# A Mamba-like mixer and a quantised FFN on eight cores: z half of W_in on raw tokens, state work beside its groups

## The chip, the cores and the metric

One Trainium2 chip, eight cores, one program. Each core owns 2048 of the 2 x 8192 tokens and one neighbour on either side (2050 columns); cores 0 to 3 hold one sequence, 4 to 7 the other. There is no communication: a core that needs the state of earlier tokens computes it from all tokens before its own, up to 48 chunks of 128. The time is the device time of the slowest core in microseconds (us), as the median of several executions.

## The reference, cut

```python
u  = layernorm(x)                                  # no weight
xn = (u - mean(u)) / sqrt(var(u) + 1e-5) * ln_g + ln_b
x_proj, z = split(xn @ W_in.T + b_in)              # 1024 -> 2 x 1024
z  = silu(z)
B  = x_proj @ W_B.T * dt.mean()                    # 16 states
x_mean = causal_conv(B, mean over D of A_bar**t)   # over all 8192 tokens
y  = (x_mean @ W_C.T + D_skip * x_proj) * z
x  = x + layernorm(y @ W_out.T + b_out + u)
h  = bit_linear(layernorm(x), w1)                  # int8 tokens, ternary weights, 4096
h  = silu(depthwise_conv3(h) + conv_b)
x  = x + layernorm(bit_linear(h, w2))
```

## The kernel before, in words

Every engine has a program of its own (`sync`, `tensor`, `vector`, `scalar`, `gpsimd`, L531, L709, L1063, L1553, L1858), an order written out by hand. `Signal` objects are semaphores: `.up(key)` marks a point, `wait_ge(*S.at(key))` waits for it. An instruction that waits holds back all that stands behind it on its engine.

Phase 1 (to `t_item`). Tokens are held transposed, channels on partitions, and each value as two bf16 parts (high in `f_xh`, low in `f_xl`), so that a product is three passes of eight 128-deep matmuls: 24. The z half has 40 groups: `GROUPS` is a list of pairs (mi, n), mi one of eight blocks of 128 output rows, n one of five blocks of 410 tokens (`TC`); the first 15 go through n with mi 0 to 2, the rest through mi 3 to 7. Group i is: 24 matmuls into PSUM bank i % 3 (L758), silu with b_in as bias on ScalarE (L1581), a store to DRAM (`s_sz`) by SyncE (L556). W_in's rows are loaded (`s_wr`), cast to the high part (`a_whi`) and subtracted to the low part (`v_wlo`).

Before the first group: dt, A_bar and its logs; M = W_B W_in from the natural W_in (L719, L724); then *runs* of 512 tokens (`RUNS`, NOWN = 5 of own ones and 12 of past ones). A run is loaded on POOL's queue (L1864), squared by ScalarE (`a_sq`, L1711), projected with M (16 states and a row of ones, L924) and its squares summed (L929) in four column bands of 32, copied by VectorE (`v_rawt`), and turned by `t_chunks` (L938). From the five own runs `v_cols` makes each token's scale and offset, `t_ab` (L946) spreads them over the partitions, and `v_norm` normalises the tokens: per block of 410 and per 128 channels two operations (L1390, L1392), ScalarE's cast (L1743) and the low part (L1396).

Beside the groups, by tables from group number to work: `AT_SQ` (squares), `AT_RUN` (one group later), `AT_CHUNKS` (one more) for the past runs; `AT_COLS` (`v_cols`, `v_u`); `AT_P` (p = A^t by Exp on ScalarE, L1595, from rows loaded by `sync`), `AT_G` one group later (`t_g`, L957: p against u, then `v_scan`), `AT_Q` (128 small Exps, L1609) and `AT_QM` one later (`t_q`, L970); `AT_TOEP`; `SPLIT_AT` (W_in's x half, times D_skip, into two parts). `AT_ABS` sums |w1| on ScalarE. ScalarE does silu(i) first in group i, then the extras; its waiting condition is `WI_T.at(i)`, group i's matmuls:

```python
e.wait_ge(*WI_T.at(i))
...
e.activation(sb_o.ap()[:, ...], ps[i % 3][:, 0:TC], AF.Silu, bias=vc("binz", mi)).then_inc(*WI_A.up("out", i))
...
if i in AT_SQ:
    a_sq(e, AT_SQ[i])
```

Phase 2: 40 *items* (`t_item`, L867; x half, 24 matmuls and one of 80 rows that adds x_mean W_C, gated on VectorE by `v_gate` with z read back), during which w1 is made ternary chunk by chunk (`g_cast`, `v_wtern`, `a_wsign`). Phase 3: W_out, the norms and the FFN, which the diff leaves as they are.

## Time and profile before

| | |
|---|---|
| median of the runs (3) | 1521.11 us (1520.61 to 1528.97) |
| profiled execution: span, first to last instruction | 1512.3 us on core 3 (cores: 1499.1 to 1512.3) |
| its own time apart from the span | not listed |
| busy TensorE / VectorE / ScalarE / GpSimd | 1272.4 / 873.4 / 815.7 / 288.2 us |
| DMA | 209.11 MB, 138 GB/s |
| chain that ended last, first parts | TensorE 38%, VectorE 22%, DMA 13%, issue 12%, ScalarE 8% |

Times in the profile are us from the span's start. PE is TensorE, PEld its weight loads, DVE VectorE, ACT ScalarE, POOL GpSimd, SP SyncE. "Idle before" is time in which the engine had nothing running, with what ended it. PEclk is TensorE's granted clock: 1.00 is 2.4 GHz, 0.50 is 1.2 GHz.

### The profile page before, as it was taken

The page shows a single profiled execution, that of the slowest core. Times are in us where ns is not written, and L with a number is a line of the kernel's source. Part 1 is how long each engine was busy: PE and PEld are TensorE (multiplying, and loading weights), DVE is VectorE, ACT ScalarE, POOL GpSimd, SP SyncE. Part 2 cuts the span into 40 slices and gives each one's busy share as a digit, 9 for nine tenths or more (in the row PEclk, how much of TensorE's full clock was granted, in tenths as well). Part 3 has the DMA queues.
Part 4 walks back from the last instruction along what each step waited for, and adds up shares of the span by engine and source line. Part 5 has one row for each costly group of instructions (what it writes and reads, how often), then busy time and mean ns, then how long its engine had stood idle before and what let it go on. Part 6 is the DMA issues. An engine that isn't in the chain of part 4 may idle for free.

```text
span 1512.3 us, 22583 instructions; the slowest of 8 cores (1499.1 to 1512.3 us)
## 1 busy us (share of the span) xinstructions
PE 1272.4 (84%) x6774; PEld 646.9 (43%) x6774; DVE 873.4 (58%) x1459; ACT 815.7 (54%) x1161; POOL 288.2 (19%) x609
## 2 busy tenths in 40 slices
PE   2685889978999799999988789658788888989977
PEld 0273344566544455554443344223243334445543
DVE  0157441543114454335677686759978888887872
ACT  1334544377895244343566463569846655665651
POOL 0000000000000122211222211258811112112101
PEclk9756889988999899999999899879999999999999
DMA  9734568677625677664543344265511011011012
GB/s 276 220 126 108 179 205 260 184 226 240 187 101 127 176 250 210 207 177 144 195 140 119 119 140 125 70 210 180 159 51 42 1 50 57 29 43 56 29 37 76
DMA packets 85892, 209.11 MB, mean 138 GB/s; under 512 B 16743, under 2 KB 45719, under 8 KB 83644
## 3 DMA queue, kind: packets, MB, share of 16 engines
q0 software_dynamic: 29680, 117.98, 24.9%
q1 hardware_dynamic: 56092, 89.69, 19.8%
q8 instruction: 56, 0.92, 0.2%
q14 instruction: 64, 0.52, 0.1%
HBM read 174.38 MB, written 33.26 MB: 137 GB/s over the span
## 4 chain that ended last, share of the span: by engine, by line
PE 38%; DVE 22%; DMA 13%; issue 12%; ACT 8%; SPq 3%; POOL 3%; DVEq 1%; ACTq 0%; POOLq 0%
PE psum L901 9%; PE psum L1058 6%; PE psum L882 6%; PE psum L1027 6%; PE psum L758 4%; DVE b_acc L1467 3%; DMA b_wca<-w_t 3%; DMA f_wr<-w_in_t 2%; DVE b_ha L1459 2%; DMA f_lab<-s_logat 2%; DMA f_xr<-x_rev_t 2%; DVE b_h L1518 2%; DVE b_ha L1456 2%; DVE b_hx L1456 2%; PE psum L929 2%
## 5 line engine op out<-in xcount | busy, mean ns | idle before, releaser
L1027 PE MATMUL psum<-b_xq,b_w1q 128*128 128x512 f16 (+2 forms) x1024 | 212.1, 353 | 47.9 <-DVE b_ev L1451 45.9
L1027 PEld LDWEIGHTS psum<-b_xq,b_w1q 128*128 128x128 fp8e4 x1024 | 97.0, 100 | 165.4 <-issue 100.6
L1058 PE MATMUL psum<-b_w2q,b_hqx 128*128 128x512 fp8e4 x512 | 131.5, 396 | 20.0 <-ACT b_w2q L1821 8.9
L1451 DVE TENSOR_TENSOR b_ev<-psum,b_rbc 128x512 f32<-128x512 f32 (+3 forms) x160 | 93.2, 585 | 60.9 <-PE psum L1027 29.2
L1058 PE MATMUL psum<-b_w2q,b_hq 128*128 128x512 fp8e4 x512 | 125.8, 388 | 1.2 <-DVE b_x2t L1549 1.2
L1467 DVE TENSOR_TENSOR b_acc<-b_acc,psum 128x384 f32<-128x384 f32 (+2 forms) x155 | 88.7, 572 | 12.1 <-ACT psum L1799 11.9
L1058 PEld LDWEIGHTS psum<-b_w2q,b_hqx 128*128 128x128 f16 x512 | 50.8, 100 | 82.3 <-issue 31.7
L1711 ACT ACTIVATE f_sq<-f_xr 128x2048 f32<-128x2048 f32 (+2 forms) x34 | 60.6, 1827 | 44.4 <-DMA f_xr<-x_rev_t 42.1
L758 PE MATMUL psum<-f_xh 128*128 128x410 bf16 x320 | 71.6, 373 | 12.9 <-ACT f_o L1581 12.9
L1058 PEld LDWEIGHTS psum<-b_w2q,b_hq 128*128 128x128 f16 x512 | 50.7, 100 | 60.0 <-issue 7.9
L1785 ACT ACTIVATE b_ha<-b_ev,c_cw 128x384 f32<-128x384 f32 (+2 forms) x80 | 50.3, 631 | 48.0 <-DVE b_ev L1451 21.3
L882 PE MATMUL psum<-f_xh,b_wxh 128*128 128x410 bf16 x320 | 64.7, 347 | 8.6 <-DVE b_y L1432 8.6
L1957 POOL COPY b_cy<-b_ev 128x2 f32<-128x2 f32 x128 | 46.5, 363 | 126.0 <-DVE b_ev L1451 121.2
L1790 ACT ACTIVATE b_hx<-b_hx,c_cw 128x384 f32<-128x384 f32 (+2 forms) x80 | 50.6, 633 | 36.3 <-DVE b_hx L1459 35.6
L1790 ACT ACTIVATE b_ha<-b_ha,c_cw 128x384 f32<-128x384 f32 (+2 forms) x80 | 50.7, 633 | 31.9 <-DVE b_ha L1459 30.3
L901 PE MATMUL psum<-b_woh,f_xh 128*128 128x512 bf16 (+1 forms) x272 | 66.3, 388 | 0.0
L1785 ACT ACTIVATE b_hx<-b_ev,c_cw 128x384 f32<-128x384 f32 (+2 forms) x80 | 50.6, 632 | 27.9 <-DVE b_ev L1451 23.1
L901 PE MATMUL psum<-b_wol,f_xh 128*128 128x512 bf16 (+1 forms) x272 | 65.0, 382 | 0.0
L901 PE MATMUL psum<-b_woh,f_xl 128*128 128x512 bf16 (+1 forms) x272 | 64.3, 379 | 0.0
L882 PE MATMUL psum<-f_xh,b_wxl 128*128 128x410 bf16 x320 | 64.1, 345 | 0.0
L758 PE MATMUL psum<-f_xh,f_xl 128*128 128x410 bf16 x320 | 64.0, 344 | 0.0
L1683 ACT ACTIVATE b_cc<-b_y,t_sc 128x1024 f32<-128x1024 f32 (+1 forms) x17 | 19.5, 1149 | 82.4 <-DVE t_sc L1232 82.4
(236 smaller groups left out, 2466.8 us busy)
## 6 DMA issues: line engine op xcount, KB each, us to landing
f_xr<-x_rev_t POOLq DMA_DIRECT2D x15, 2048.0 KB, 11.4
f_pk<-w_t POOLq DMA_DIRECT2D x16, 1024.0 KB, 8.0
b_wca<-w_t POOLq DMA_DIRECT2D x32, 512.0 KB, 5.2
b_wcb<-w_t POOLq DMA_DIRECT2D x32, 512.0 KB, 5.3
b_wck<-w_t POOLq DMA_DIRECT2D x32, 512.0 KB, 3.9
f_xt<-xo_t SPq DMA_DIRECT2D x5, 1640.0 KB, 11.3
s_sz<-f_o SPq DMA_DIRECT2D x40, 205.0 KB, 4.5
b_gz<-s_sz SPq DMA_DIRECT2D x40, 205.0 KB, 4.5
```

Of the source, the lines that this page charges most:

```text
L758: e.matmul(ps[i % 3][:, 0:TC], wz(pi == 1, mi % 3, k), xs(pi == 2, k, n * TC, TC), start=pi == 0 and k == 0, stop=pi == 2 and k == KD - 1) ...
L882: e.matmul(out, w[:, mo * D + k * 128:mo * D + k * 128 + 128], xs(pi == 2, k, c, TC), start=pi == 0 and k == 0, stop=False).then_inc(*GT_T ...
L901: e.matmul(out, ys(pi == 2, k, t * 128, h), wo[:, k * D + half * 512:k * D + half * 512 + 512], start=False, stop=pi == 2 and k == KD - 1) ...
L1027: e.matmul(win(p, g), w1s_of(k, g) if p == 0 else w1_of(k, g), sb_xq.ap()[:, k * WX:k * WX + width(p)], start=k == 0, stop=k == KD - 1).th ...
L1058: e.matmul(ps[4 + (t % 2) * 2 + half], hq_of(t, kh), sb_w2q.ap()[:, kh * D + half * 512:kh * D + half * 512 + 512], start=kh == 0, stop=kh ...
L1451: e.tensor_tensor(ev(p, g, COLS[p] + 2 - n, n), win(p, g), sb_rbc.ap()[:, 0:n], op=ALU.mult).then_inc(*F_V.up("ev", p, g))
L1456: e.scalar_tensor_tensor(hs, ev(p, g, 1, n), cwb[:, g * 3 + 1:g * 3 + 2], hs, op0=ALU.mult, op1=ALU.add).then_inc(*F_V.up())
L1467: e.tensor_tensor(acc, acc, abs_of(p, g), op=ALU.max).then_inc(*F_V.up("max", p, g))
L1711: e.activation(caps(sb_sq, h * 4 * 512, [[KD * 512, 128], [512, 4], [1, n]]), caps(sb_xr, o, [[2 * KD * 512, 128], [512, 4], [1, n]]), AF. ...
L1785: e.activation(hs_of(p, g), ev(p, g, 0, COLS[p]), AF.Copy, scale=cwb[:, g * 3:g * 3 + 1]).then_inc(*F_A.up("tap0", p, g))
L1790: e.activation(hs_of(p, g), hs_of(p, g), AF.Silu, bias=cwb[:, 96 + g:97 + g]).then_inc(*F_A.up("silu", p, g))
L1957: e.tensor_copy(carry(g), ev(p, g, COLS[p], 2)).then_inc(*F_G.up("out", p, g))
```

## The change

The z half takes raw tokens: x is only cast (`a_xhi`) and split (`v_xlo`), per block of 410 in one operation each of 3280 columns. The norm's weight goes into W_in by `v_wg`, one product per block of 128 rows. What is left of the norm, -mean W g and (W ln_b + b_in)/scale, is one more matmul of 102 rows (`t_rows`): six rows per weight block (`t_ur`, `v_ur`, `t_up`, `a_up`, `v_up`) and six per token block (`t_stat`, `a_stat`, `t_bcast`, `a_chain`, `v_stat`, `s_rows`, which moves them by DMA). At eviction `v_evz` multiplies by the token's scale, `silu` runs from SBUF, and POOL's `g_mul` multiplies by the scale once more, as y is scaled too. The x half does the same, so `v_gate` becomes one product.

The state: own tokens are projected from the split tokens (`t_own`), past tokens come in 24 runs of 256 with three buffers, their layout made contiguous, and loaded on POOL behind `g_mul`. `setup` work (dt, M) goes beside groups 2 to 7. One table entry now names the group of every engine's share: `a_sq` and `t_run` of a run have the same group, as have p and `t_g`, q and `t_q`. p and q go four and two to a group, q is an argument product on VectorE (`v_qarg`) and one Exp of 2064 columns. W_in's x half starts to be split at group 31 instead of 32, `AT_TOEP` moves from 36 to 29. Phases 2 and 3 keep their order.

```diff
-AT_SQ = {2 + p: NOWN + p for p in range(12)}
-AT_RUN = {3 + p: NOWN + p for p in range(12)}
-AT_CHUNKS = {4 + p: NOWN + p for p in range(12)}
-AT_COLS = 16
-AT_DBC = 17
-AT_P = {18 + j: (2 * j, 2 * j + 1) for j in range(8)}
-AT_G = {19 + j: (2 * j, 2 * j + 1) for j in range(8)}
-AT_AM = 27
-AT_Q = {27 + j: (j // 2, j % 2) for j in range(8)}
-AT_QM = {28 + j: (j // 2, j % 2) for j in range(8)}
-AT_WCT = 17
-AT_TOEP = 36
...
+AT_RUN = {6: (0,), 7: (1,), 8: (2, 3), 9: (4,), 10: (5,), **{11 + j: (6 + 2 * j, 7 + 2 * j) for j in range(9)}}
+AT_STAT = {0: 0, 1: 1, 3: 2, 6: 3, 9: 4}
+AT_BCAST = {0: 0, 1: 1, 4: 2, 6: 3, 9: 4}
+AT_SPLIT = {0: 1, 2: 2, 5: 3, 8: 4}
+AT_UR = {0: 1, 1: 2, 10: 3, 12: 4, 16: 5, 18: 6, 20: 7, 30: 8, 31: 9, 32: 10, 34: 11, 35: 12, 36: 13, 37: 14, 38: 15}
+AT_UP = {i + 1: j for i, j in AT_UR.items()}
+AT_WZ = {0: 1, 1: 2, 12: 3, 13: 4, 17: 5, 19: 6, 24: 7}
+AT_WZLD = {6: 3, 7: 4, 12: 5, 13: 6, 17: 7}
+AT_OWN = {13: 0, 14: 1, 15: 2, 16: 3, 17: 4}
+AT_OWNT, AT_REV = 18, 19
+AT_COLS = 20
+AT_DBC = 20
+AT_SHIFT = 22
+AT_G = {21 + j: tuple(range(4 * j, 4 * j + 4)) for j in range(4)}
+AT_AM = 24
+AT_Q = {25 + j: (2 * j, 2 * j + 1) for j in range(4)}
+AT_WCT = 25
+AT_TOEP = 29
+AT_ABS = {**{20 + j: (j,) for j in range(5)}, **{25 + j: (5 + 2 * j, 6 + 2 * j) for j in range(4)},
+          **{29 + j: (13 + j,) for j in range(3)}}
...
-    def s_xt(e, n):
-        if n > 1:
-            e.wait_ge(*XN_V.at("lo", n - 2, KD - 1))
-        e.dma_start(out=caps(sb_xt, (n % 2) * KD * TC, [[2 * KD * TC, 128], [TC, KD], [1, TC]]),
-                    in_=capd(d_xt, n * TC, [[KD * TLOC, 128], [TLOC, KD], [1, TC]])).then_inc(*XTLD[n % 2].dma(n))
...
+    def s_rows(e, n):
+        c = n * TC
+        e.wait_ge(*SS_V.at("ialo", n))
+        e.wait_ge(*SS_V.at("mulo", n))
+        for p0, step, m, r0 in ((0, 32, 4, 96), (0, 64, 2, 100)):
+            e.dma_start(out=sb_xms.ap()[r0:r0 + m, c:c + TC], in_=caps(sb_rsrc, p0 * TC, [[step * TC, m], [1, TC]])
+                        ).then_inc(*RWST.dma(n))
+        e.wait_ge(*SS_A.at("sqrt", n))
+        e.dma_start(out=capd(s_ia, c, [[2304, 1], [1, TC]]), in_=sb_tmp.ap()[0:1, :]).then_inc(*IAST.dma(n))
...
-                e.wait_ge(*WI_A.at("out", i - 3))
-            for pi in range(3):
-                for k in range(KD):
-                    e.matmul(ps[i % 3][:, 0:TC], wz(pi == 1, mi % 3, k), xs(pi == 2, k, n * TC, TC),
-                             start=pi == 0 and k == 0, stop=pi == 2 and k == KD - 1).then_inc(*WI_T.up(i))
-            if i in AT_RUN:
-                t_run(e, AT_RUN[i])
...
+            t_main(e, i)
+            if i == 0:
+                t_up(e, 0)
+            else:
+                t_rows(e, i - 1)
+            if i in AT_UP:
+                t_up(e, AT_UP[i])
...
+            if i in AT_STAT:
+                t_stat(e, AT_STAT[i])
+            if i in AT_UR:
+                t_ur(e, AT_UR[i])
...
+            for v in AT_RUN.get(i, ()):
+                t_run(e, v)
+                if v:
+                    t_chunks(e, v - 1)
+            if i in AT_BCAST:
+                t_bcast(e, AT_BCAST[i])
...
+            if i in AT_OWN:
+                t_own(e, AT_OWN[i])
...
+    def t_main(e, i):
+        mi, n = GROUPS[i]
+        e.wait_ge(*WS_V.at(mi))
+        if mi == 0:
+            e.wait_ge(*XN_V.at("lo", n))
+        if i > 2:
+            e.wait_ge(*WI_V.at("ev", i - 3))
+        for pi in range(3):
+            for k in range(KD):
+                e.matmul(ps[i % 3][:, 0:TC], wz(pi == 1, mi % 3, k), xs(pi == 2, k, n * TC, TC),
+                         start=pi == 0 and k == 0, stop=False).then_inc(*WI_T.up("main", i))
+    def t_rows(e, i):
+        mi, n = GROUPS[i]
+        e.wait_ge(*UC_V.at("row", mi))
+        e.wait_ge(*RWST.at(n))
+        e.matmul(ps[i % 3][:, 0:TC], sb_wzs.ap()[0:KROW, mi * 128:mi * 128 + 128], sb_xms.ap()[0:KROW, n * TC:(n + 1) * TC],
+                 start=False, stop=True).then_inc(*WI_T.up("rows", i))
...
+    def t_bcast(e, n):
+        e.wait_ge(*SS_A.at("copy", n))
+        if n:
+            e.wait_ge(*SS_V.at("mulo", n - 1))
+        for f, b in ((KMU, 7), (KE2, 6)):
+            e.matmul(ps[b][:, 0:TC], col_bc(k1(f)), st_of(n), start=True, stop=True).then_inc(*SS_T.up("bc", n, b))
...
+    def t_own(e, n):
+        e.wait_ge(*SU_V.at("mghl"))
+        if n:
+            e.wait_ge(*OW_V.at("add", n - 1))
+        else:
+            e.wait_ge(*SS_V.at("mulo", NTC - 1))
+        for pi in range(3):
+            for k in range(KD):
+                g = k % 4
+                e.matmul(ps[7][32 * g:32 * g + 32, 0:TC], sb_mghl.ap()[:, (pi == 1) * 256 + k * 32:(pi == 1) * 256 + k * 32 + 32],
+                         xs(pi == 2, k, n * TC, TC), start=pi == 0 and k < 4, stop=pi == 2 and k > 3,
+                         tile_position=(0, 32 * g)).then_inc(*OW_T.up("proj", n))
...
+    def t_run(e, v):
+        x = sb_xr.ap()[:, (v % 3) * KD * RW:(v % 3 + 1) * KD * RW]
+        if v > 1:
+            e.wait_ge(*CH_V.at(v - 2))
+        elif v == 0:
+            e.wait_ge(*SU_V.at("m"))
+        else:
+            e.wait_ge(*SH_V.at("c12"))
+        e.wait_ge(*SU_V.at("mg"))
+        e.wait_ge(*XRLD[v % 3].at(v))
+        for k in range(KD):
+            g = k % 4
...
+    def v_wg(e, j):
+        w = wr3(j)
+        e.wait_ge(*UC_T.at("rb", j))
+        e.tensor_tensor(w, w, caps(sb_k1, KG, [[356, 128], [32, KD], [0, 128]]), op=ALU.mult).then_inc(*WM_V.up("g", j))
...
+    def v_xlo(e, n):
+        o = n * TC + TC
+        e.wait_ge(*XN_A.at(n))
+        e.tensor_tensor(caps(sb_xl, o, [[KD * XR, 128], [XR, KD], [1, TC]]),
+                        caps(sb_xt, (n % 2) * KD * TC, [[2 * KD * TC, 128], [TC, KD], [1, TC]]),
+                        caps(sb_xh, o, [[KD * XR, 128], [XR, KD], [1, TC]]), op=ALU.subtract).then_inc(*XN_V.up("lo", n))
+    def v_stat(e, n):
+        t, r = sb_tmp.ap(), sb_rsrc.ap()
+        e.wait_ge(*SS_A.at("musq", n))
+        e.wait_ge(*SS_T.at("bc", n, 6))
+        e.tensor_tensor(t, ps[6][:, 0:TC], t, op=ALU.subtract).then_inc(*SS_V.up("var", n))
+        e.wait_ge(*SS_V.last())
+        e.tensor_scalar(t, t, 0.0, 1.0 + EPS, op0=ALU.max, op1=ALU.mult).then_inc(*SS_V.up("var2", n))
+        e.wait_ge(*SS_A.at("muhi", n))
+        e.tensor_tensor(r[32:64, :], ps[7][32:64, 0:TC], r[32:64, :], op=ALU.subtract).then_inc(*SS_V.up("mulo", n))
+        e.wait_ge(*SS_A.at("sqrt", n))
+        e.reciprocal(ac(n), t).then_inc(*SS_V.up("a", n))
+        e.wait_ge(*SS_A.at("iahi", n))
+        e.tensor_tensor(r[96:128, :], t[96:128, :], r[96:128, :], op=ALU.subtract).then_inc(*SS_V.up("ialo", n))
+    def v_evz(e, i):
+        mi, n = GROUPS[i]
+        e.wait_ge(*SS_V.at("a", n))
+        if i > 2:
+            e.wait_ge(*XZ[i % 3].at(i - 3))
+        e.wait_ge(*WI_T.at("rows", i))
+        e.tensor_tensor(o_of(i), ps[i % 3][:, 0:TC], ac(n), op=ALU.mult).then_inc(*WI_V.up("ev", i))
...
+    def v_qarg(e, w):
+        q, h = divmod(w, 2)
+        if w == 0:
+            e.wait_ge(*G_T.end())
+            e.wait_ge(*P_A.end())
+        elif w > 1:
+            e.wait_ge(*Q_T.at(w - 2))
+        e.tensor_tensor(caps(sb_q2[w % 2], 0, [[16 * NQ, 128], [4 * NQ, 4], [NQ, 4], [1, NQ]]),
+                        caps(sb_la, h * 64 + q * 4, [[128, 128], [16, 4], [1, 4], [0, NQ]]),
+                        caps(sb_i01, 0, [[NQ, 128], [0, 4], [0, 4], [1, NQ]]), op=ALU.mult).then_inc(*Q_V.up(w))
...
-    def v_norm(e, n):
-        e.wait_ge(*XTLD[n % 2].at(n))
-        e.wait_ge(*AB_A.at(n))
-        for k in range(KD + 1):
-            if k < KD:
-                x = xt_of(n, k)
-                e.scalar_tensor_tensor(x, x, vc("gc", k), ab_of(n, 0), op0=ALU.mult, op1=ALU.mult).then_inc(*XN_V.up())
-                e.wait_ge(*XN_V.last())
-                e.scalar_tensor_tensor(x, ab_of(n, 1), vc("gc", k), x, op0=ALU.mult, op1=ALU.add
-                                       ).then_inc(*XN_V.up("x", n, k))
-            if k:
-                e.wait_ge(*XN_A.at(n, k - 1))
-                e.scalar_tensor_tensor(xs(1, k - 1, n * TC, TC), xt_of(n, k - 1), vc("bc", k - 1), xs(0, k - 1, n * TC, TC),
-                                       op0=ALU.add, op1=ALU.subtract).then_inc(*XN_V.up("lo", n, k - 1))
...
-            e.wait_ge(*WI_T.at(i))
-            if i > 2:
-                e.wait_ge(*XZ[i % 3].at(i - 3))
-            e.activation(sb_o.ap()[:, (i % 3) * TC:(i % 3) * TC + TC], ps[i % 3][:, 0:TC], AF.Silu, bias=vc("binz", mi)
-                         ).then_inc(*WI_A.up("out", i))
-            for j in range(3, NZ):
-                if LAST[j - 3] == i:
-                    a_whi(e, j)
-            if i in AT_SQ:
-                a_sq(e, AT_SQ[i])
...
+            if i in AT_STAT:
+                a_stat(e, AT_STAT[i])
...
+            if i in AT_WZ:
+                a_whi(e, AT_WZ[i])
+            for v in AT_RUN.get(i, ()):
+                a_sq(e, v)
+            if i in AT_BCAST:
+                a_chain(e, AT_BCAST[i])
+            if i in AT_SPLIT:
+                a_xhi(e, AT_SPLIT[i])
...
+            if i in AT_G:
+                for s in AT_G[i]:
+                    e.wait_ge(*LAB[s % 4].at(s))
                     if s > 1:
                         e.wait_ge(*G_T.at(s - 2))
-                    e.activation(sb_p.ap()[:, (s % 2) * D:(s % 2) * D + D], sb_lab.ap()[:, (s % 2) * D:(s % 2) * D + D], AF.Exp,
+                    if s == 0:
+                        e.wait_ge(*CONST2.end())
+                    e.activation(sb_p.ap()[:, (s % 2) * D:(s % 2) * D + D], sb_lab[s % 4].ap(), AF.Exp,
                                  scale=sb_pcol.ap(), accum_out=sb_pss.ap()[:, s:s + 1]).then_inc(*P_A.up(s))
...
+            for w in AT_Q.get(i, ()):
+                e.wait_ge(*Q_V.at(w))
+                e.activation(sb_q2[w % 2].ap(), sb_q2[w % 2].ap(), AF.Exp).then_inc(*Q_A.up(w))
...
+            e.wait_ge(*WI_V.at("ev", i))
+            e.activation(o_of(i), o_of(i), AF.Silu).then_inc(*WI_A.up("silu", i))
...
+        g_xt(e, 0)
+        g_xt(e, 1)
+        g_run(e, 0)
+        for i in range(len(GROUPS)):
+            if i in (0, 3, 6):
+                g_xt(e, 2 + i // 3)
+            if i == 5:
+                g_run(e, 1)
+                g_run(e, 2)
+            if i in AT_WXLD:
+                g_wr(e, AT_WXLD[i])
+            g_mul(e, i)
+            for v in AT_RUN.get(i, ()):
+                if v + 3 < NRUN:
+                    g_run(e, v + 3)
...
+    def g_run(e, v):
+        if v == 1:
+            e.wait_ge(*SU_T.at("mt", KD - 1))
+        elif v > 2:
+            e.wait_ge(*RN_T.at("sq", v - 3, 1))
+        e.dma_start(out=sb_xr.ap()[:, (v % 3) * KD * RW:(v % 3 + 1) * KD * RW], in_=d_xr[:, v * KD * RW:(v + 1) * KD * RW]
+                    ).then_inc(*XRLD[v % 3].dma(v))
...
+    def g_mul(e, i):
+        mi, n = GROUPS[i]
+        e.wait_ge(*WI_A.at("silu", i))
+        e.tensor_tensor(o_of(i), o_of(i), ac(n), op=ALU.mult).then_inc(*WI_G.up("out", i))
...
+    def a_stat(e, n):
+        for h in range(2):
+            if n or h:
+                e.wait_ge(*SS_T.at("sq", n if h else n - 1, 1 - h))
+            e.wait_ge(*XTLD[n % 2].at(n))
+            e.activation(caps(sb_sqo, 0, [[4 * TC, 128], [1, 4 * TC]]),
+                         caps(sb_xt, (n % 2) * KD * TC + h * 4 * TC, [[2 * KD * TC, 128], [1, 4 * TC]]), AF.Square
+                         ).then_inc(*SS_A.up("sq", n, h))
+        e.wait_ge(*SS_T.at("sq", n, 1))
+        e.activation(st_of(n), ps[6][:, 0:TC], AF.Copy).then_inc(*SS_A.up("copy", n))
```

## Rows read from the trace of the kernel before

**Rows 1.** Stretches (us): busy time of each engine, granted clock, DMA share, GB/s

```profile
core 3: us, PE busy (x) PEld busy (x) DVE busy (x) ACT busy (x) POOL busy (x), PEclk, DMA share, GB/s
0.00:147.00 147.00, 83.39 (x445) 52.03 (x446) 59.23 (x134) 44.21 (x56) 6.62 (x11) 0.75 0.60 183
147.00:301.00 154.00, 140.24 (x921) 69.26 (x919) 56.60 (x96) 73.77 (x72) 10.97 (x14) 0.92 0.66 205
301.00:392.00 91.00, 76.05 (x449) 57.05 (x450) 32.96 (x43) 64.03 (x76) 4.75 (x9) 0.83 0.75 224
392.00:485.00 93.00, 89.27 (x582) 44.45 (x581) 18.35 (x25) 81.37 (x172) 6.31 (x12) 1.00 0.46 131
```

**Rows 2.** Timeline of TensorE: start, us, line, operation; group 3, and one full group

```profile
146.38 2.89 PE L758 MATMUL psum<-f_xh 128*128 128x410 bf16 x8 [12.91 <-ACT f_o L1581]
...
281.31 1.55 PE L758 MATMUL psum<-f_xh 128*128 128x410 bf16 x8
...
285.47 1.55 PE L758 MATMUL psum<-f_xh 128*128 128x410 bf16 x8
```

**Rows 3.** Timeline of TensorE: a run of 512 tokens between two groups

```profile
243.77 1.92 PE L924 MATMUL psum<-f_xr,f_mg 128*32 128x512 f32 x16
...
247.34 1.07 PE L938 MATMUL psum<-f_sel,f_rawt 128*128 128x18 f32 x8
248.26 1.55 PE L758 MATMUL psum<-f_xh 128*128 128x410 bf16 x8
```

**Rows 4.** Groups by line and form: busy us, mean ns of one, idle before

```profile
L1711 ACT ACTIVATE f_sq<-f_xr 128x1024 f32<-128x1024 f32 x2 | 2.1, 1057 | 1.8 <-PE psum L929 1.8
L1581 ACT ACTIVATE f_o<-psum,c_vec 128x410 f32<-128x410 f32 x40 | 23.7, 598 | 30.0 <-PE psum L758 29.8
L1366 DVE TENSOR_TENSOR f_xl<-f_wr,f_xh 128x1024 bf16<-128x1024 f32 x8 | 9.7, 1225 | 50.2 <-ACT f_xh L1731 50.2
L1451 DVE TENSOR_TENSOR b_ev<-psum,b_rbc 128x386 f32<-128x386 f32 x32 | 17.9, 559 | 25.6 <-PE psum L1027 24.7 <-issue 0.2
L1338 DVE RECIPROCAL f_col<-f_col 128x47 f32<-128x47 f32 x1 | 0.5, 453 | 0.1
L1338 DVE RECIPROCAL f_col<-f_col 128x18 f32<-128x18 f32 x1 | 0.3, 266 | 0.1
L1518 DVE TENSOR_TENSOR b_h<-b_ha,b_kbc 128x2048 int8<-128x2048 f32 x13 | 29.7, 2288 | 8.9 <-ACT b_kbc L1830 8.9
L1923 POOL TENSOR_SCALAR b_wck<-b_wck,t_colw 128x1024 f32<-128x1024 f32 x32 | 36.4, 1137 | 4.8 <-DMA b_wck<-w_t 3.5
```

**Rows 5.** Timeline of ACT and TensorE in the stretch of p and t_g

```profile
304.08 1.28 ACT L1595 ACT_TABLE_LOAD   x1 [7.59 <-DMA f_lab<-s_logat]
305.38 1.15 ACT L1595 ACTIVATE f_p<-f_lab,f_pcol 128x1024 f32<-128x1024 f32 x1
...
306.98 7.06 PE L957 MATMUL psum<-f_u,f_p 128*128 128x64 f32 x32 [7.08 <-ACT f_p L1595]
...
371.54 6.76 PE L957 MATMUL psum<-f_u,f_p 128*128 128x64 f32 x32 [5.05 <-DVE f_h L1407]
...
384.23 3.68 PE L957 MATMUL psum<-f_u,f_p 128*128 128x64 f32 x32
```

**Rows 6.** DMA issues: KB and median us to landing; then those of f_pk

```profile
f_xr<-x_rev_t POOLq DMA_DIRECT2D x15, 2048.0 KB, 11.4
f_pk<-w_t POOLq DMA_DIRECT2D x16, 1024.0 KB, 8.0
...
DMA to landing us min/median/max: 5.0/8.0/14.2
```

**Rows 7.** Timeline of VectorE: v_cols, v_u and the memsets, first and last

```profile
281.57 0.21 DVE L1317 COPY f_raw<-psum 128x54 f32<-128x54 f32 x1 [4.11 <-PE psum L938]
...
300.33 1.02 DVE L1131 MEMSET f_cf<- 128x512 f32 x2
```

**Rows 8.** Timeline of TensorE: one t_q

```profile
445.43 3.60 PE L970 MATMUL psum<-f_q,f_h 128*17 128x129 f32 x32
```

**Rows 9.** Timeline of TensorE: first item, its wait for x_mean, and the matmul behind the last item

```profile
484.67 1.55 PE L882 MATMUL psum<-f_xh,b_wxh 128*128 128x410 bf16 x8
...
492.69 0.50 PE L886 MATMUL psum<-b_xms,b_wcs 80*128 80x410 bf16 x1 [3.70 <-DVE b_xms L1270]
...
676.19 0.39 PE L896 MATMUL psum<-b_bo,c_on 33*128 33x512 bf16 x1
```

899 lines of the change are left out of this document (542 added, 357 removed).

## The prediction

> **What bounds the kernel now.** I read four views in this order: busy time by stretch, the timeline of TensorE over the z groups, the groups by line and form, and the DMA issues with their time to landing. Up to 485 us the kernel does the state and the z half of W_in; the rest (from t_item on) takes the other 1027 us and is nearly untouched, so the answer lies in when item 0 starts. [rows 1] show where TensorE waits: it is busy 83 of the first 147 us, 140 of the next 154 (runs of past tokens), 76 of 91 (t_g) and 89 of 93 (t_q). A z group by itself is 24 matmuls, from 281.31 to 285.47: 4.16 us [rows 2]. A 512-token run adds 4.49 us (243.77 to 248.26 in [rows 3]). So the only long idle stretch is the start: until 146.38, where TensorE had stood for 12.91 us [rows 2], only three of 40 groups are done, because the statistics must exist before a token can be normalised. Afterwards the queues are written so that each engine works ahead: AT_SQ squares a run one group before AT_RUN projects it, AT_P makes p one group before AT_G uses it, and silu of group i waits for nothing but its own matmuls.
>
> **What the change does to the order.** It removes v_norm (120 DVE operations) and lets the first matmul start once the first tokens and weights have landed. But it also moves silu: the mean/offset matmul of group i (t_rows) is issued after t_main(i+1), v_evz(i) waits for it, and ACT's silu(i) waits for v_evz(i). ACT's extras of group i+1 (squares, p, q) are queued behind silu(i), and TensorE's extras of group i+1 wait for them; AT_SQ and AT_P are gone, so both sides now carry the same index. Hence, inside each group with extras: TensorE runs main(i+1) while ACT has nothing it may start; then ACT works while TensorE waits. Let E be the end of main plus rows (4.16 + 0.17 = 4.33 us). The group's length is the chain that starts at E, plus 4.33.
> After E comes v_evz, 0.6 us (the 386-column PSUM product took 0.559 [rows 4]), then silu 0.6 [rows 4]: ACT is free at E+1.2, or E+2.5 if a table load of 1.28 comes first. The load does stand behind the wait: at 304.08 it begins only after 7.59 us of waiting for a DMA, and the ACTIVATE follows at 305.38 [rows 5].
> The Trainium skill ("ScalarE: Activation LUTs", What ACT_TABLE_LOAD costs) adds a drain of some 1.38 us to each 1.28 us load. The two rows just named leave 0.02 us for it, so the trace disagrees, and I charge 1.28.
>
> **Start, up to the end of main and rows of group 11.** xo_t block 0 (1.64 MB) shares the DMA engines with weights and constants; 2 MB landed in 11.4 us at the median [rows 6], so tokens, W and constants are there at 14. Scaling W (1.2, as an SBUF product [rows 4]), its cast 1.05, the token cast of 3280 columns 3.0 and the low part 3.8 (scaled from 1057 and 1225 ns for 1024 columns [rows 4]) end at 24: main(0) starts there, not at 113. It and its followers run at half clock after idle time, 7 us instead of 4.2. Main(0) ends at 31. ACT is queued behind a_up(0), which waits for it, so the squares (2 x 1.5, each waiting for TensorE's use of the one before) and the copy of the sums end at 37; the weight row of block 1 and a_whi(1) end at 41; Square and Copy of the broadcast mean, two DVE steps, and Sqrt with its load (1.8) at 45; reciprocal (2.75: 453 and 266 ns for 47 and 18 columns [rows 4] give 6.4 ns a column) and one low part at 48; v_wlo(1) stands behind all that on DVE, so main(1) starts at 50. The same chain, from its end at 58, lets main(2) start at 77. E of group 3 is 90. Groups 3 to 5 take 20, 16 and 9 (squares, dt, Ln, t_mt, casts), groups 6 to 11 take 13, 13, 11, 15, 13 and 11 (chains of statistics, first runs): E of group 12 = 211, bounds 190 (full clock throughout) and 225 (loads at the 14.2 us maximum of [rows 6] once more).
>
> **Groups 12 to 19, two 256-token runs each.** What squares and projections cost is unchanged (48 chunks before and after; the five own runs are replaced by t_stat and t_own); what changes is when a load may start. Before, POOL's queue held the loads alone, and each began as soon as its buffer was free. Now there are three buffers of 1 MB and the loads stand among g_mul. The second run of a group is loaded on POOL behind g_mul of the group before, which waits for silu, so it is issued at E+1.2 plus the product. No row shows a POOL product of 410 columns; the nearest is 1137 ns for a 1024-column TENSOR_SCALAR [rows 4]: between 0.46 (by columns) and 1.14 (whole), and I take 0.9 towards the upper one, for its second input. Issue E+2.2. 1 MB landed in 5.0 us at best, 8.0 at the median under the traffic of t_g [rows 6]; this stretch carries less, so 5.6: E+7.8. Two squares of 1.06 [rows 4] end at E+9.9, last matmuls and t_chunks at E+11.0, plus 4.33: 15.3. Eight are 122; t_own adds 5 x 1.2 and t_ownt 4 on the path: 132. Bounds: 14.2 a group (5.0 landing, 0.5 product) gives 124, and 17.7 with 8.0 landing plus a half-clock loss gives 154. If the load were not waited for, ACT's four squares would set 10.9.
> [...]
>
> **Group 20 and the first p.** v_cols, v_u and the memsets ran from 281.57 to 301.35 [rows 7]; here v_dbc (2.0 of waits, 1.3) precedes them, v_wg and v_ur (1.6) follow, and only then v_evz(20), silu(20) and P(0). That is some 28 us after E; minus nothing hidden, since TensorE has but 9 us of own work there. t_g of four states at half clock 10 to 11.5, plus 4.33: group 20 and 21 together 42 (bounds 39 and 46).
> **Groups 22 to 24, four states each.** silu with load, Exp load, 1.15 of p: first t_g at E+5.0. Four t_g of 1.8 (3.68 for two [rows 5]), held by p and scan, end at E+12.6: 17.0 at full clock. But TensorE stood 5.0 us: after 5.05 and 7.08 us the same pairs took 6.76 and 7.06 instead of 3.68 [rows 5], so half clock adds up to 4.5; I take 19.3. Three are 58 (51 to 65).
> **Groups 25 to 28, two t_q each.** silu and load E+2.5, Exp load and 2064 columns (1.9, as f_sq's 2048) E+5.7; qarg on DVE (2.29 for 2048 columns [rows 4]) is hidden. Two t_q of 3.6 [rows 8] end at E+12.9: 17.2, with half clock 21.5; 19.3 again. Four are 77 (69 to 86).
> **Groups 29 to 39.** The eight with a weight split are DVE's: v_evz 0.6, up-row, v_wg, v_wmul 1.2 each, cast 1.05, v_wlo 1.23, next v_evz: 8.3. The other three 6 to 7: 85 (75 to 95).
> Item 0 then starts at 211+132+42+58+77+85 = 605 instead of 484.67 [rows 9]: +120.
>
> **Items.** The xm round trip moves beneath groups 30 to 39, so item 0's wait of 3.70 us [rows 9] and the slow restart behind it go; v_xmstack (3.5) is covered by item 0's own 24 matmuls. Were that cover gone, up to 5 us would come back. 40 items took 191.5 (484.67 to 676.19 [rows 9]); 40 x 4.33 are 173. The chain of w1 chunks, two buffers deep, keeps half of the 18: -9 (0 to -18). Sum for the profiled execution: 1512.3 + 120 - 9 = 1623; its own time is not listed apart from its span, so I put it at the median of the runs shown, 1521.1, which leaves 8.8 us around the span and gives 1632. The ends of all terms together give 1566 and 1708.
>
> **Rivals.**
> 1. Faster: TensorE is the bound. If the queues do not alternate, because ACT's and DVE's extras turn out to be ready when TensorE comes to them, TensorE's own work counts: 40 x 4.33 = 173; past runs, same columns as twelve of 512, 54; t_ur and t_up 26 (16 x 1.6); statistics, broadcast and own 27 (5 x 5.4, by the 1.73 us that eight banded matmuls of 512 columns take between their starts in [rows 3], half of 247.34 less 243.77); t_mt and the like 11; t_g 29; t_q 29: 349, plus 24 of start and 20 for v_cols: 393, so 1521 - 92 - 9 = 1420. It decides where the chain after E is shorter than TensorE's own extras. For: 64 us of idle TensorE before 147 us [rows 1], which the change attacks. Against: rows(i) cannot pass main(i+1) in TensorE's queue. 13%.
> 2. The alternation holds but is cheap: run loads land before they are wanted (10.9 a group, -35) and 5 us of waiting costs no clock (-16): 1581. Against: POOL's order, and the 6.76 us row. 10%.
> 3. The drain of rival tables: if each of some 30 switches on the path cost another 1.38, +41: 1673. The sentences on the page above are its source. Against: 304.08 to 305.38. 5%.
> The main case has 72%. Slower than 1% takes it and rivals 2 and 3, less some main cases that reach down to no change: 0.81; faster 0.13; same 0.06. (1% is about what a measurement of this kernel can tell.) The range 1560 to 1685 leaves out rival 1 and the tail above.
>
> **What would show it.** Right: the second main starts near 50 us; TensorE idle before the second run of groups 12 to 19, released by DMA or the squares, period 15 us; idle of 5 us before the first t_g and t_q, released by ACT, half clock behind; item 0 near 605. Wrong: TensorE over 90% busy between 150 and 400 us, or item 0 before 500.

## The result, and the profile after

The changed kernel takes 1766.32 us (median of 5 executions) against 1520.61 before: 1.159 times as long, 95% interval 1.155 to 1.163. The profiled execution took 1764.6 us, its span 1763.0 on core 4 (cores: 1740.7 to 1763.0). In some executions one die ran at a lower clock and took longer: these are in the medians and in no ratio, each ratio is against the kernel before in the same session, and where only one other execution was left its time is given alone. The forecast was 1632, range 1560 to 1685: slower, as said, but by 246 us where 111 were forecast, and outside the range.

By stretch, in the same columns as [rows 1]; the borders are the ends of groups that the prediction used:

```profile
core 4: us, PE busy (x) PEld busy (x) DVE busy (x) ACT busy (x) POOL busy (x), PEclk, DMA share, GB/s
0.00:241.00 241.00, 142.46 (x945) 72.90 (x946) 75.54 (x120) 88.67 (x94) 18.79 (x29) 0.87 0.46 116
241.00:439.00 198.00, 127.97 (x998) 74.84 (x986) 28.21 (x61) 40.52 (x47) 18.30 (x23) 0.71 0.43 102
439.00:492.00 53.00, 28.60 (x152) 22.10 (x152) 26.12 (x40) 14.36 (x20) 3.57 (x5) 0.61 0.38 117
492.00:569.00 77.00, 60.17 (x276) 50.52 (x274) 24.80 (x43) 30.52 (x40) 4.89 (x7) 0.65 0.35 111
569.00:632.00 63.00, 33.78 (x370) 20.89 (x372) 21.01 (x13) 40.78 (x33) 10.69 (x13) 0.73 0.58 176
632.00:732.00 100.00, 65.92 (x464) 35.16 (x453) 46.01 (x67) 25.15 (x37) 15.83 (x19) 0.83 0.33 89
```

Item 0 starts at 731.6 us instead of 484.7, +246.9; everything after it takes 1031.4 instead of 1027.6. Up to there TensorE is busy 459 us (the sum of the rows), in the kernel before 389 [rows 1]. So 70 us of the loss are busy time, and the other 177 us are waits. Nearly all of the 70 is the lower clock (0.61 to 0.87 above, against 0.75 to 1.00): e8_ev_early below does the same work up to item 0 in 394 us of busy time, at a mean granted clock of 0.88 where the changed kernel has 0.76.

One group with two runs, all engines: start, us, and in brackets the idle time with its releaser:

```profile
285.31 0.34 PE L1012 MATMUL psum<-b_xms,f_wzs 102*128 102x410 bf16 x1
...
285.75 0.58 DVE L1539 TENSOR_TENSOR f_o<-psum,f_abc 128x410 f32<-128x410 f32 x1 [4.88 <-PE psum L1012]
286.43 0.54 ACT L1930 ACTIVATE f_o<-f_o 128x410 f32<-128x410 f32 x1 [11.18 <-DVE f_o L1539]
...
287.13 0.91 POOL L2317 TENSOR_TENSOR f_o<-f_o,f_abc 128x410 f32<-128x410 f32 x1 [23.19 <-ACT f_o L1930]
287.99 1.12 POOL L2293 DMA_DIRECT2D f_xr<-x_rev_t  x2
...
299.40 1.94 PE L1136 MATMUL psum<-f_xr,f_mg 128*32 128x256 f32 x16 [8.84 <-DMA f_xr<-x_rev_t]
299.41 2.01 ACT L2029 ACTIVATE f_sqp<-f_xr 128x1024 f32<-128x1024 f32 x2 [10.53 <-DMA f_xr<-x_rev_t]
```

Read it downwards. E(14), the end of main(14) and of the matmul of group 13's rows, is at 285.6; then come eviction, silu and product, and only now, at 287.99, the two loads that stand behind the product. The first of them is the second run of this very group, 14. TensorE and ScalarE both wait for it until 299.4. In the kernel before, the run matmuls waited for loads twice, 6.4 us in all. The page's groups and DMA issues show that it is no exception (columns as in [rows 4] and [rows 6]):

```profile
L2317 POOL TENSOR_TENSOR f_o<-f_o,f_abc 128x410 f32<-128x410 f32 x40 | 44.1, 1101 | 616.5 <-ACT f_o L1930 463.8
...
L1136 PE MATMUL psum<-f_xr,f_mg 128*32 128x256 f32 x384 | 36.3, 480 | 61.8 <-DMA f_xr<-x_rev_t 56.7
...
f_xr<-x_rev_t POOLq DMA_DIRECT2D x24, 1024.0 KB, 10.8
```

The run matmuls waited 56.7 us for f_xr in eight groups, and 1 MB took 10.8 us to land at the median, nearly as long as 2 MB before [rows 6].

The first group with four t_g on TensorE (compare [rows 5]):

```profile
498.02 13.89 PE L1159 MATMUL psum<-f_u,f_p 128*128 128x64 f32 x64 [5.06 <-ACT f_p L1919]
511.70 2.90 PE L1004 MATMUL psum<-f_xh 128*128 128x410 bf16 x8
514.43 1.55 PE L1004 MATMUL psum<-f_xh,f_xl 128*128 128x410 bf16 x8
```

After 5.06 us of idleness 64 matmuls take 13.89 us, about twice the 7.06 that 32 took at the low clock [rows 5], and the group behind them starts slowly too: 2.90 for its first eight, where 1.55 is usual.

The queue of ScalarE in group 21, with the rows of p late:

```profile
464.37 1.28 ACT L1919 ACT_TABLE_LOAD   x1
465.66 1.15 ACT L1919 ACTIVATE f_p<-f_lab,f_pcol 128x1024 f32<-128x1024 f32 x1
...
477.39 1.15 ACT L1919 ACTIVATE f_p<-f_lab,f_pcol 128x1024 f32<-128x1024 f32 x1 [9.36 <-DMA f_lab<-s_logat]
```

And in groups 29 to 31, where the prediction had seen nothing, ScalarE, GpSimd and the f_pk load chase each other:

```profile
647.20 0.53 ACT L1930 ACTIVATE f_o<-f_o 128x410 f32<-128x410 f32 x1
647.89 1.04 POOL L2317 TENSOR_TENSOR f_o<-f_o,f_abc 128x410 f32<-128x410 f32 x1 [9.19 <-ACT f_o L1930]
648.88 0.59 POOL L2303 DMA_DIRECT2D f_pk<-w_t  x1
...
655.98 1.91 ACT L2018 ACTIVATE f_pk<-f_pk 128x2048 f32<-128x2048 f32 x1 [8.25 <-DMA f_pk<-w_t]
...
657.89 0.53 ACT L1930 ACTIVATE f_o<-f_o 128x410 f32<-128x410 f32 x1
```

These lines are of groups 29 and 30. ScalarE sums |w1| of a chunk, then does silu; g_mul follows, then the load of the next chunk (648.88), which ScalarE waits for (8.25 us) before it may do the next silu. One turn takes 10.7 us.

### The profile page after: what moved, and what is told of

The parts are those of the page before. It is cut to its first block, busy times and chain, and to the rows that moved or that the text cites. A ratio compares the mean times of both kernels' runs of the same rounds, so it can differ in the third digit from the quotient of the medians.

```text
span 1763.0 us, 24476 instructions; the slowest of 8 cores (1740.7 to 1763.0 us)
## 1 busy us (share of the span) xinstructions
PE 1341.2 (76%) x7554; PEld 700.1 (40%) x7554; DVE 927.4 (53%) x1501; ACT 792.6 (45%) x1055; POOL 339.2 (19%) x661
## 4 chain that ended last, share of the span: by engine, by line
PE 47%; DVE 21%; DMA 12%; issue 10%; ACT 6%; POOL 2%; DVEq 1%; SPq 0%; ACTq 0%; POOLq 0%
PE psum L1004 9%; PE psum L958 8%; PE psum L977 7%; PE psum L1260 6%; PE psum L1229 5%; DMA f_xr<-x_rev_t 5%; DVE b_acc L1791 3%; DMA f_pk<-w_t 3%; PE psum L1159 3%; DVE b_h L1842 2%; DVE b_ha L1783 2%; DVE b_ha L1780 2%; DVE b_hx L1780 2%; PE psum L1141 2%; PE psum L1136 1%
## 5 line engine op out<-in xcount | busy, mean ns | idle before, releaser
L2317 POOL TENSOR_TENSOR f_o<-f_o,f_abc 128x410 f32<-128x410 f32 x40 | 44.1, 1101 | 616.5 <-ACT f_o L1930 463.8
L1004 PE MATMUL psum<-f_xh 128*128 128x410 bf16 x320 | 87.2, 433 | 29.0 <-DVE f_xl L1707 18.3
L1539 DVE TENSOR_TENSOR f_o<-psum,f_abc 128x410 f32<-128x410 f32 x40 | 23.3, 583 | 134.8 <-PE psum L1012 134.7
L1654 DVE COPY f_rawt<-psum 128x256 f32<-128x256 f32 x24 | 10.2, 425 | 151.4 <-PE psum L1141 147.3
L1930 ACT ACTIVATE f_o<-f_o 128x410 f32<-128x410 f32 x40 | 21.8, 544 | 145.0 <-DVE f_o L1539 144.8
L1136 PE MATMUL psum<-f_xr,f_mg 128*32 128x256 f32 x384 | 36.3, 480 | 61.8 <-DMA f_xr<-x_rev_t 56.7
L2029 ACT ACTIVATE f_sqp<-f_xr 128x1024 f32<-128x1024 f32 x48 | 47.9, 1046 | 73.5 <-DMA f_xr<-x_rev_t 72.8
L1159 PE MATMUL psum<-f_u,f_p 128*128 128x64 f32 x256 | 55.8, 421 | 27.0 <-ACT f_p L1919 27.0
L1004 PE MATMUL psum<-f_xh,f_xl 128*128 128x410 bf16 x320 | 69.6, 366 | 0.0
L2328 POOL COPY b_ev<-b_cy 128x2 f32<-128x2 f32 x128 | 37.1, 290 | 164.9 <-DVE b_ha L1783 80.5
## 6 DMA issues: line engine op xcount, KB each, us to landing
f_xr<-x_rev_t POOLq DMA_DIRECT2D x24, 1024.0 KB, 10.8
```

The lines of the kernel that those rows point to most:

```text
L1004: e.matmul(ps[i % 3][:, 0:TC], wz(pi == 1, mi % 3, k), xs(pi == 2, k, n * TC, TC), start=pi == 0 and k == 0, stop=False).then_inc(*WI_T.up ...
L1136: e.matmul(ps[3 + v % 2][32 * g:32 * g + 32, 0:RW], mg[:, k * 32:k * 32 + 32], x[:, k * RW:k * RW + RW], start=k < 4, stop=False, tile_pos ...
L1159: e.matmul(ps[6 + s % 2][:, dc * 64:dc * 64 + 64], sb_p.ap()[:, (s % 2) * D + dc * 128:(s % 2) * D + dc * 128 + 128], caps(sb_u, s * NC, [ ...
L2029: e.activation(sb_sqp.ap()[:, h * 4 * RW:h * 4 * RW + 4 * RW], sb_xr.ap()[:, o:o + 4 * RW], AF.Square).then_inc(*RN_A.up("sq", v, h))
```

## The experiments

The stretches between the first matmuls of certain groups, read from each profiled timeline of TensorE, in us:

| kernel | to group 12 | 12 to 19 | 20, 21 | 22 to 24 | 25 to 28 | 29 to 39 | item 0 at | median |
|---|---|---|---|---|---|---|---|---|
| changed kernel | 236.2 | 196.5 | 53.1 | 78.1 | 63.4 | 104.3 | 731.6 | 1766.3 |
| e1_loads_first | 236.2 | 125.8 | 53.8 | 76.7 | 71.6 | 109.3 | 673.4 | 1708.7 |
| e3_lookahead | 218.0 | 106.2 | 52.3 | 59.6 | 67.8 | 111.3 | 615.2 | 1651.8 |
| e7_abs_spread | 214.8 | 106.3 | 55.5 | 59.4 | 37.3 | 86.9 | 560.2 | 1602.3 |
| e8_ev_early | 216.4 | 106.3 | 57.2 | 47.1 | 36.8 | 87.3 | 551.1 | 1589.3 |
| e10_repaired | 207.8 | 106.2 | 45.8 | 47.1 | 42.8 | 76.9 | 526.6 | 1562.4 |

### e1_loads_first: the order of GpSimd's queue

```diff
-            g_mul(e, i)
             for v in AT_RUN.get(i, ()):
                 if v + 3 < NRUN:
                     g_run(e, v + 3)
+            g_mul(e, i)
```

> The changed kernel with one edit on GpSimd: in each group the loads of the next runs stand ahead of g_mul instead of behind it, so a load starts when its buffer is free and not when silu and the product are done. Theory A (load order; the step of the prediction): the wait of 5.5 to 10.6 us for f_xr before the second run of groups 12 to 19 goes, because the load is issued some 9 us earlier; what is left is the chain silu, four squares, second run: about 14.5 us a group instead of 24.8. Eight groups: -75, total 1665 to 1700 against 1766. Rival B (the loads are limited by the DMA engines and the queue, 10.8 us for each pair): each load only lands where the next one now waits, the wait moves to the first run, total above 1735.

Measured: 1708.7 us, 1.125 of before (1.123 to 1.128); groups 12 to 19 took 125.8 us, 70.7 less. TensorE, the second run of a group:

```profile
277.19 1.07 PE L1136 MATMUL psum<-f_xr,f_mg 128*32 128x256 f32 x16 [0.67 <-DVE f_raw L1658]
```

The run of 277.19 waits 0.67 us, for a copy and not for its load. Theory A holds for the stretch, 75 us expected and 70.7 found. The total is 9 us above its range: only 57.6 us of the gain reached it, as groups 25 to 39 gave 13 back. With their issues spread out, the loads landed in 7.7 us at the median instead of 10.8.

### e2_one_load, e6_pieces_2k, e12_row_pitch: why 1 MB takes so long to land

```diff
                 if v + 3 < NRUN:
+                    if v > 6 and v % 2:
+                        e.wait_ge(*XRLD[(v + 2) % 3].at(v + 2))
                     g_run(e, v + 3)
```

> The changed kernel with one wait added on GpSimd from group 11 on: the second load of a group is issued only when the first one has landed, so only one 1 MB load of f_xr is in flight at a time. Theory A (two loads issued 0.5 us apart share the DMA engines, so the one that is wanted first lands with the other, after 10.8 us): the first one lands in 5 to 6.5 us, the wait before the second run of each group falls by about 4.5 us, total 1725 to 1740. Rival B (1 MB in this layout of 8 KB pieces takes 10 us on its queue even alone): landing stays near 10, the second one comes 10 us later and is waited for too, total 1766 or above, up to 1800.

Measured: 1766.0 us, no gain. GpSimd's queue, the first load of a group and the wait until it had landed:

```profile
334.41 0.59 POOL L2295 DMA_DIRECT2D f_xr<-x_rev_t  x1
343.25 0.53 POOL L2295 DMA_DIRECT2D f_xr<-x_rev_t  x1 [8.24 <-DMA f_xr<-x_rev_t]
```

And the two stretches in which the first and then the second load were in flight, columns as in the table by stretch above:

```profile
core 3: us, PE busy (x) PEld busy (x) DVE busy (x) ACT busy (x) POOL busy (x), PEclk, DMA share, GB/s
334.41:342.77 8.36, 1.66 (x16) 1.07 (x13) 0.62 (x2) 0.00 (x0) 0.59 (x2) 0.73 0.61 151
343.25:348.20 4.95, 4.95 (x48) 2.99 (x44) 0.62 (x2) 1.53 (x2) 0.53 (x1) 0.50 0.64 212
```

In the eight groups the first load, alone on its queue, was used after 7.4 to 11.5 us, 9.5 at the mean against 10.3 in the changed kernel. So the second load costs it about 1 us and not half, and theory A, which said 5 to 6.5, is wrong. But rival B, that 1 MB takes 10 us even alone, is wrong as well: the second loads landed in 4.9 to 6.6 us in the five groups where the trace has their landing, and in 5.0 in the stretch shown. The stretches differ in what moves beside the load. In the first, 8.36 us at 151 GB/s are 1.26 MB: the load and 0.2 MB more, the store of the group's f_o, which the sync engine asks for when the same product is done. In the second, 4.95 us at 212 GB/s are the load alone. The four first loads with only that store beside them took 7.4 to 8.8 us, the four with 0.5 or 1 MB more (a block of W_in, or rows of p) 9.9 to 11.5. So in these groups the landing goes with the company on the other queues, and grows by more than its bytes; no run moves the store or the weight load away to show it as the cause.

e6_pieces_2k stores the runs so that each is read in pieces of 2 KB:

```diff
-in_=d_xr[:, v * KD * RW:(v + 1) * KD * RW]
+in_=capd(d_xr, v * 2 * RW, [[NRUN * KD * RW, 128], [NRUN * 2 * RW, KD // 2], [1, 2 * RW]])
```

> The changed kernel with x_rev_t stored in DRAM in the other order, so that a run's 1 MB is read in 512 pieces of 2 KB instead of 128 pieces of 8 KB; everything else is kept. With one load in flight at a time it still took 8.4 to 11.4 us to land. Theory A (the 8 KB pieces are what is slow: the kernel before moved 2 MB in 11.4 us in 2 KB pieces): f_xr lands in 6 to 8 us at the median instead of 10.8, the waits before the second runs shrink by 3 us each, total 1735 to 1750. Rival B (the size of the pieces is not what sets it, but the traffic and the time until a single load is served): landing stays between 10 and 11.5, total 1762 to 1772.

Measured: 1763.6 and 1779.9 us. Time to landing, last column:

```profile
f_xr<-x_rev_t POOLq DMA_DIRECT2D x24, 1024.0 KB, 11.4
```

e12_row_pitch sets the rows further apart in DRAM:

```diff
-    d_xr = DT("x_rev_t", [128, NRUN * KD * RW])
+    d_xr = DT("x_rev_t", [128, NRUN * KD * RW + 1024])
```

> The changed kernel with 4 KB of unused columns behind each of the 128 rows of x_rev_t in DRAM, so that rows stand 196 KB apart instead of 192 (in the kernel before they stood 260 KB apart); loads, bytes, pieces of 8 KB and order are untouched. Theory A (the distance of the rows is why 1 MB takes 8.4 to 11.4 us to land even alone, where the kernel before moved 2 MB in 11.4): f_xr lands in 6 to 8 us at the median, the wait before the second runs falls by 3 to 4 us each, total 1730 to 1745. The Trainium skill (DMA: Bandwidth & Descriptors, Latency and other measured facts) has such an effect for rows 2 MB and more apart, cured by 4 KB of padding. Rival B (the distance does not matter; a load's landing has a part that does not shrink with its bytes): landing stays at 10 to 11.5, total 1758 to 1772.

Measured: 1758.3 us, 1.164 of before (1.155 to 1.174).

```profile
f_xr<-x_rev_t POOLq DMA_DIRECT2D x24, 1024.0 KB, 10.6
```

Neither the pieces nor the distance of the rows matters here, as rival B said both times; the second e6 execution is 8 us above its range. The other half of B in e12, a part of the landing that does not shrink with the bytes, is not shown: e2 has 1 MB landing in 4.9 us. The Trainium skill (DMA: Bandwidth & Descriptors, Latency and other measured facts) has transfers slow down for rows 2 MB and more apart, and at 4 MB recover with 4 KB of padding; at 192 KB these runs show nothing of it.

### e5_consts_first and e9_hold_tokens: the start

```diff
-        s_wr(e, 0)
-        s_wr(e, 1)
         for t, d in ((sb_vec, d_vec), (sb_wbt, d_wbt), (sb_sel, d_sel), (sb_la, d_alog), (sb_id, d_id)):
             e.dma_start(out=t.ap(), in_=d).then_inc(*CONST.dma())
+        s_wr(e, 0)
+        s_wr(e, 1)
```

> The changed kernel with one edit on the sync engine: the five constant tables (289 KB) are loaded ahead of the first two blocks of W_in instead of behind them. Theory A (main(0) is late because c_id, asked for at 5.8 us, lands at 25.4 behind 4.3 MB of tokens): c_id lands before 14 us and the first block of W_in before 20, main(0) starts at 28 to 32 instead of 36.6, total 1755 to 1761. Rival B (every load of the start waits behind the tokens alike, whatever the order): the block of W_in takes the place of c_id, main(0) stays at 36 and the total at 1764 to 1768.

Measured: 1769.8 and 1775.5 us; now the block of W_in was late, at 23.3, and main(0) began at 35.4 instead of 36.6: rival B, with totals 2 to 7 us above its range.

```diff
         g_xt(e, 0)
+        e.wait_ge(*XTLD[0].at(0))
         g_xt(e, 1)
         g_run(e, 0)
```

> The changed kernel with one wait added on GpSimd at the start: token block 1 and the first run (2.6 MB) are asked for only when block 0 has landed. Theory A (everything asked for in the first 7 us lands together at 20 to 25 us because some 6 MB share the DMA engines; which is ahead in a queue does not matter, as moving the constants ahead showed): with 2.6 MB less, block 0, the first weights and c_id land by 14 to 16 us, main(0) starts at 25 to 28 instead of 36.6 and main(12) some 9 us earlier, total 1752 to 1760. Rival B (the start is held by the chain behind main(0), and block 1 or the first run now comes too late for it): main(12) and the total unchanged.

Measured: 1753.6 us. TensorE at the start, first of the changed kernel, then of e9:

```profile
25.42 0.58 PE L1033 MATMUL psum<-c_id,f_k 128*2 128x128 f32 x2 [16.99 <-DMA c_id<-ident]
36.62 2.89 PE L1004 MATMUL psum<-f_xh 128*128 128x410 bf16 x8 [10.61 <-DVE f_xl L1513]
```

```profile
16.53 0.59 PE L1033 MATMUL psum<-c_id,f_k 128*2 128x128 f32 x2 [8.12 <-DMA c_id<-ident]
27.73 2.89 PE L1004 MATMUL psum<-f_xh 128*128 128x410 bf16 x8 [10.61 <-DVE f_xl L1513]
```

Both steps come 9 us earlier, and so does group 12 (227.2 instead of 236.2), and item 0 8 us earlier (723.8): theory A. The order in a queue did not help; fewer bytes in flight did.

### e3_lookahead: the order ahead of the eviction, on all engines

VectorE's part; ScalarE's silu and GpSimd's g_mul move in the same way, the run loads and the sync engine's loads for p ahead of them:

```diff
-            v_evz(e, i)
+            if i:
+                v_evz(e, i - 1)
+        v_evz(e, len(GROUPS) - 1)
```

> The changed kernel with its lookahead given back, everything else kept: on ScalarE, VectorE and GpSimd the work at eviction of group i-1 (silu, the product with the token's scale, g_mul) stands behind the extras of group i instead of ahead of them, run loads stand ahead of g_mul, and the sync engine's loads for p stand ahead of the store. Theory A (the loss is the alternation of TensorE with ScalarE and VectorE, not TensorE's own work): groups 12 to 19 fall from 24.8 to 11 or 12 us each (-100), t_g groups from 25.6 to about 13 and with full clock (-45), t_q and the weight groups -30, start -15: item 0 at 530 to 560 instead of 731.6, total 1565 to 1595. Rival B (DMA is the bound of these groups): item 0 stays above 650, total above 1690. Rival C (half clock of t_g is a property of those matmuls and not of the idle time before them): t_g stays at 3.5 us each and the gain of that stretch is 20 instead of 45.

Measured: 1651.8 us, 1.087 of before (1.084 to 1.089), a gain of 115 us where theory A wanted 171 to 201. Groups 12 to 19 fell by 90 us, nearly as expected; the t_g groups by some 20 instead of 45; those of t_q and the weights did not fall at all. Rival B (item 0 above 650, total above 1690) is refuted. TensorE over two t_g groups:

```profile
383.67 7.47 PE L1159 MATMUL psum<-f_u,f_p 128*128 128x64 f32 x64 [0.25 <-ACT f_p L1921]
390.98 1.55 PE L1004 MATMUL psum<-f_xh 128*128 128x410 bf16 x8
...
399.31 13.89 PE L1159 MATMUL psum<-f_u,f_p 128*128 128x64 f32 x64 [3.83 <-ACT f_p L1921]
412.99 2.47 PE L1004 MATMUL psum<-f_xh 128*128 128x410 bf16 x8
```

The same 64 matmuls: 7.47 us behind 0.25 us of idleness, 13.89 behind 3.83. Rival C is refuted. But the second wait also shows that the lookahead was not whole: p stood behind silu, silu behind v_evz, and that behind the scans of t_g (e8 below tests it).

### e7_abs_spread and e8_ev_early: what held the rest

e7, on top of e3 (g_pk now stands ahead of g_mul, where the buffer comes free):

```diff
-AT_ABS = {**{20 + j: (j,) for j in range(5)}, **{25 + j: (5 + 2 * j, 6 + 2 * j) for j in range(4)},
-          **{29 + j: (13 + j,) for j in range(3)}}
+AT_ABS = {20: tuple(range(6)), **{15 + c: (c,) for c in range(6, NCK)}}
```

> The kernel of e3_lookahead (1651.8 us, item 0 at 615) with the 16 chunks of the |w1| sum placed otherwise: six in group 20, where ScalarE waits for v_cols and v_u, then one in each of groups 21 to 30, and each load of f_pk is asked for as soon as its buffer is free instead of behind g_mul. Theory A (in groups 25 to 31 ScalarE stands before a load of f_pk that was asked for behind the silu queued after the sum of the chunk before, a loop of 10.7 to 12 us): groups 25 to 28 fall by 4 to 5 us each, 29 to 32 by 20 to 25 together, item 0 near 570, total 1600 to 1615. Rival B (those groups are held by VectorE's argument products and weight work): total 1640 or above.

Measured: 1602.3 us (1.055; 1.051 to 1.060): groups 25 to 28 fell by 30 us, 29 to 39 by 24. Theory A; placing the sums and their loads otherwise, which ends the turn of load, sum, silu and product, was worth 50 us.

e8, on top of e7:

```diff
+            if 20 <= i < 25:
+                v_evz(e, i - 1)
```

> The kernel of e7_abs_spread with one more move: in groups 20 to 24 VectorE's v_evz(i-1) stands ahead of that group's scans and column work instead of behind them. Theory A (p of group i+1 waits behind silu(i-1), which waits for v_evz(i-1) behind the scans; TensorE then stands 3.8 us before t_g and runs its 64 matmuls at 1.2 GHz, 13.9 us instead of the 7.5 of the one group without that wait): groups 22 to 24 run at 13 to 15 us each, 15 to 25 us less than e7_abs_spread. Rival B (p waits for its rows from DRAM, 10 us to landing): t_g stays at 13.9 us and the total within 5 us of e7_abs_spread.

Measured: 1589.3 us (1.046; 1.043 to 1.049). Groups 22 to 24 fell by 12.3 us, a little under theory A's 15 to 25: two ran without a wait, the last again stood 3.8 us for p. Two of its stretches, columns as above (PEclk is the granted clock):

```profile
core 0: us, PE busy (x) PEld busy (x) DVE busy (x) ACT busy (x) POOL busy (x), PEclk, DMA share, GB/s
386.00:393.20 7.20, 7.20 (x65) 7.13 (x65) 5.47 (x10) 4.64 (x7) 0.00 (x0) 1.00 0.97 256
413.20:426.70 13.50, 13.50 (x64) 13.50 (x65) 5.36 (x9) 7.05 (x10) 1.53 (x2) 0.50 0.12 31
```

The same instruction, TensorE without a gap in both: granted 1.00, with no wait before, and 0.50, behind 3.8 us of waiting. The DMA engines were nearly full in the first and nearly idle in the second, so it is not their traffic that slows the matmuls.

### e10_repaired: how far it can be carried

Five more moves of the same kind, the diff of two of them:

```diff
+            if i in SPLIT_AT:
+                v_wmul(e, SPLIT_AT[i])
+                v_wlo(e, SPLIT_AT[i])
             if i == 0:
                 v_up(e, 0)
...
-            if i == AT_COLS:
+            if i == AT_REV:
                 for s in range(2, 4):
                     s_lab(e, s)
```

> The kernel of e8_ev_early (1589.3 us, item 0 at 551) with five more moves, to see how far the change can be carried: token block 1 and the first run asked for after block 0; four chunks of |w1| in group 20 and two each in groups 25 and 26, so that p(0) does not stand behind six of them; the rows of p for states 2 and 3 and b_out asked for one or two groups earlier; in the weight groups the split of block j ahead of the row of block j+1. Theory A (what is left in the first phase are waits of this kind, TensorE's own work there, 394 us, is that of the kernel before, 389): start -9, groups 20 and 21 -16, b_out -6, weight groups -8: item 0 near 512, total 1545 to 1560, still above the kernel before (1519 to 1521), because the statistics chain of groups 0 to 10, v_u and the weight rows keep TensorE idle for more than before. Rival B (the moves only shift the waits): total within 10 us of 1589.

Measured: 1562.4 us, 1.026 of before (1.019 to 1.032). 27 us gained, 2 less than theory A asked for at least (item 0 at 526.6, not 512). It doesn't reach the kernel before, and no version tried does. TensorE is busy 391.5 us up to item 0, so the 42 us that item 0 is still late are nearly all waits too; that kernel's waits are put down, among others, to the squares of the statistics (19.2 us), to the low parts of tokens and weights (27.1) and to the copy behind v_u (13.7). No run takes these away.

### e11_same_group: the converse, in the kernel before

```diff
-AT_RUN = {3 + p: NOWN + p for p in range(12)}
+AT_RUN = {2 + p: NOWN + p for p in range(12)}
-AT_G = {19 + j: (2 * j, 2 * j + 1) for j in range(8)}
+AT_G = {18 + j: (2 * j, 2 * j + 1) for j in range(8)}
```

> The kernel BEFORE, with nothing of the change but its rule that one table entry names the group of every engine's share: AT_RUN = AT_SQ, AT_CHUNKS, AT_G = AT_P and AT_QM = AT_Q, each one group earlier than before. Silu still waits for its own group's matmuls only, loads, buffers and amounts of work are untouched. Theory A (working one group ahead is what kept TensorE fed): each of 12 run groups has TensorE wait 2 to 3 us for silu and four squares, each of eight t_g pairs 4.3 us for silu, two table loads and the first p, and then runs at 1.2 GHz for 3.1 us more, the t_q groups 1 to 2 us: 30 + 59 + 12, total 1600 to 1630. Rival B (slack elsewhere takes it up, and the loss of the change came from its loads and its longer chain at eviction alone): total below 1545.

Measured: 1648.1 us, 1.081 of before (1.069 to 1.094). For whom TensorE waited: us in total, times, longest:

```profile
PE psum L929 <- ACT f_sq L1711: 63.0, 22, 20.5
PE psum L957 <- ACT f_p L1595: 49.6, 8, 13.6
...
PE psum L970 <- ACT f_q L1609: 39.2, 8, 5.8
```

In the kernel before, the same view has 16.0, 10.1 and 3.7 us. Four tables, each one group earlier, cost some 125 us, about half of what the whole change costs. Theory A holds in kind, but the total is 18 us above its range. Its shares were off: the t_q groups waited 39 us where 12 were expected, and of the 63.0 us before L929 45 lie in three groups (20.5, 12.2 and 12.2), while the other nine waited 1 to 2 us each.

## Why the prediction had the sign right and the size wrong

The sign, and the mechanism with 72% behind it (TensorE and ScalarE take turns), came out: e3 and e11 show it from both sides. The size did not. Term by term, borders as in the prediction:

| stretch | predicted | its bounds | measured |
|---|---|---|---|
| E of group 12 at | 211 | 190 to 225 | 240.6 |
| groups 12 to 19 | 132 | 124 to 154 | 198.0 |
| 20 and 21 | 42 | 39 to 46 | 53.8 |
| 22 to 24 | 58 | 51 to 65 | 76.7 |
| 25 to 28 | 77 | 69 to 86 | 62.6 |
| 29 to 39 | 85 | 75 to 95 | 99.9 |
| the rest against before | -9 | -18 to 0 | +3.8 |

**The landing, the step that failed most.** The chain of a run group was drawn right: loads issued at E+2.2 said, E+2.4 measured, released by DMA. Then "this stretch carries less, so 5.6": measured from issue to the waiting matmul 11.4 in the group shown, and 8.3 to 12.2 in the eight groups, 10.3 at the mean. That is 37 of the 66 us missed here. The nearest rows said 8.0 for 1 MB and 11.4 for 2 MB [rows 6]; going below both for want of traffic was an argument without a row. e2 shows where it failed: a load with nothing beside it did land in 5.0 us, but the load that is waited for goes out together with the store of f_o, in some groups also with a block of W_in, and in the changed kernel with a second load 0.5 us behind, and none of these was priced. Pieces and row distance do not set it (e6, e12); that the company does is read from e2 and not tested by itself. The other 29 us are mostly the low clock, which the sum left at nothing here and put into its upper bound alone: 0.71 was granted over the stretch, and t_ownt, priced at 4 us, took 7.4 in group 18. e1_loads_first shows the rest of the chain: with the load out of the way a group takes 15.7 us, where rival 2's 10.9 and the same share of t_own and t_ownt make 12.2.

The product on GpSimd took 0.90 to 2.75 us, 1.10 at the mean of 40, where 0.9 was said. The Trainium skill (GPSIMD Engine Reference, Elementwise) has 4497 ns for an add of 2048 fp32 columns; scaled by columns, an estimate of 0.9 us for 410. The shortest here meet it, the mean is above it.

**The price of the low clock.** "Half clock adds up to 4.5": four t_g took 13.9 us instead of 7.5, and the z group behind them 5.4 to 7.0 instead of 4.3, so 7.5 to 9 in all, and the forecast took only half of the 4.5 as its middle. The idle time before them was nearly right, 5.0 said and 5.06 to 6.36 measured. [rows 5] has 3.1 to 3.4 us for each slow pair, and both pairs of a group were slow.

**The start.** Tokens, W and constants at 14 us: c_id landed at 25.4, since 4.3 MB of tokens were asked for with it. The prediction had scaled the landing of one 2 MB load and left its neighbours out. Main(0) was 12.6 us late by it, of 29.6 at the end of the stretch; 11.3 of these are left at the end of group 3, and groups 3 to 11 add 18, up to 4 us each.

**Group 20.** v_u was right; that the rows of p for states 2 and 3 are asked for behind the store of group 20, and so only after its silu and product, was not seen: ScalarE waited 9.36 us for them (477.39 above).

**t_q, too dear.** Two t_q were taken at 3.6 each from [rows 8], a row in which TensorE goes at the pace of single Exps: 16 of them take 4.79 us there, 0.30 each, beside 32 matmuls (ScalarE, kernel before):

```profile
443.71 4.79 ACT L1609 ACTIVATE f_q<-f_i,f_la 128x129 f32<-128x129 f32 x16
```

With the Exps done the 64 took 3.74 at the low clock (TensorE):

```profile
592.17 3.74 PE L1172 MATMUL psum<-f_q,f_h 128*17 128x129 f32 x64 [8.40 <-ACT f_q L1923]
```

and 2.14 at the high one in e8. The wait before them was too cheap in turn: it ended at E+6.5 to E+8.6 instead of E+5.7, as the sums of |w1| stand in the same queue. A duration taken from an engine that is being fed is the feeder's.

**Groups 29 to 39.** Four weight groups in a row take 8.4 to 8.8 us, 8.3 said; the miss is the f_pk turn in 29 to 31. There, as in 25 to 28, the sum of |w1| stands ahead of silu, and the next chunk's load behind the product: the same pattern as the run loads, which the prediction did see.

**Items.** The wait at item 0 was to go; that its cover might be gone was named, at up to 5 us. It is there, 4.34 us, since VectorE comes to v_xmstack only behind the last split and v_evz(39) (all engines):

```profile
735.33 0.58 DVE L1539 TENSOR_TENSOR f_o<-psum,f_abc 128x410 f32<-128x410 f32 x1
735.83 1.22 DVE L1469 CAST b_xms<-f_xm 80x2050 bf16<-80x2050 f32 x1
...
737.15 2.95 DVE L1471 TENSOR_TENSOR b_xms<-f_xm,b_xms 16x2050 bf16<-16x2050 f32 x1
...
740.25 0.50 PE L962 MATMUL psum<-b_xms,b_wcs 102*128 102x410 bf16 x1 [4.34 <-DVE b_xms L1471]
```

The 40 items took 188.6 us instead of 191.5, so 3 of the 9 us forecast. The last 6.7 us of this term lie behind the items, in what the diff leaves as it is, and stay open.

**The rivals and the signs.** TensorE-bound (13%): its work is indeed the same, 394 us in e8_ev_early up to item 0 against 389, but never the bound. The drain of table loads (5%): 464.37 and 465.66 above leave 0.01 us for it. Rival 2 was wrong in both halves. Of the signs, the waits before the second runs (released by DMA) and before t_g and t_q (released by ScalarE) came; the second main started at 60.2 and not near 50, and the period was 25 us and not 15. The range left no room for two mis-sized landings at once, though the longest row read, 14.2 us in [rows 6], would have made groups 12 to 19 some 200 us long.

## What to carry to other kernels

When a change makes an engine's extras share a group with those of the engine that consumes them, price it as a chain, and look in every queue (also SP's and GpSimd's) for loads that now stand behind the eviction: each closes a loop whose turn is the landing time. Take a landing from a row, not below it on an argument, and list what all queues ask for at the same moment: here 1 MB landed in 5.0 us by itself and was used after 7.4 to 11.5 beside a store and a weight load. Where a wait of a few us (3.8 to 6.4 here) opens before short matmuls, charge the low clock for all of them and for the start of the group behind.

## What was not expected of the hardware

0.2 MB of company on another queue went with 7.4 to 8.8 us for a load of 1 MB that landed in 4.9 to 6.6 us without it (e2). TensorE's granted clock stayed at 0.50 for 13.5 us of t_g matmuls without a gap (e8), after 3.8 us of idleness, while in the changed kernel the bf16 matmuls of 410 columns behind t_g were back at full speed after the first eight (511.70 to 514.43). And 64 KB asked for at 5.8 us landed with the megabytes around it, at 25.4.
